# Tokens of the residual loaded tile by tile, and the first groups of the shift FFN placed among the attention's last units

### Which function is being tuned?

```python
x = L0_attn_x                                            # (8, 1024, 128)
x = _layernorm(x + _L0_attn_ref(x, ...))   # two windowed attentions (128 tokens, 16 heads of 8), fused, own layernorm
x = _layernorm(x + _L0_ffn_ref(x, ...))    # shift FFN
x = _layernorm(x + _L1_attn_ref(x, ...))   # causal linear attention
x = _layernorm(x + _L1_ffn_ref(x, ...))    # gated FFN, 128 -> 512 -> 512 -> 512 -> 128

# the shift FFN
x_prev = concatenate([zeros((B, 1, C)), x[:, :-1, :]], axis=1)
xr = mu_r * x + (1.0 - mu_r) * x_prev
xk = mu_k * x + (1.0 - mu_k) * x_prev
r = sigmoid(xr @ W_r.T)
k_act = square(relu(xk @ W_k.T))
out = r * (k_act @ W_v.T)
```

### What was edited?

- The first count holds eight loads (`projT`, `winT`, `bq`, `cst`, `fw`); `woutT`, `bout`, `gamma` and `beta` have a count of their own, `out_in`. PE projects after the first of the three constants, and makes the bias product behind the second projection.
- `xTw` has two buffers; each window's transposed tokens and its tile of X are loaded together, one window ahead. The loads of `w4` move from ACT's queue to SyncE's, behind window 3.
- The shift FFN's weights are scaled by DVE in window 1, and POOL's constants of the third stage are made in windows 0 to 3.
- The FFN's groups 0 and 1 are placed among the steps of windows 63 to 66 on every engine, and a group waits only for its own four tiles.

```diff
-        loads.append((cst[:], a["cst"]))
         projT = ...; winT = ...
+        bq = ...
+        loads.append((cst[:], a["cst"]))
+        fw = ...
+        first_loads, loads = loads, []
         woutT = ...; bout = ...; gamma = ...; beta = ...
-        first_loads, loads = loads, []
+        out_loads, loads = loads, []
...
         def _(sp):
-            sp.dma_start(xTw[:], xT_win[:, 0, :]).then_inc(xT_in, 16)
-            for b in range(BATCH):
-                sp.dma_start(X[:, ts, :], x_tok[:, ts, :]).then_inc(x_in, 16)
+            def window(w, i):
+                sp.dma_start(xTw[i][:], xT_win[:, bass.ds(w, 1), :]...).then_inc(xT_in, 16)
+                sp.dma_start(tile_of(X, w), x_tok[:, bass.ds(w, 1), :]...).then_inc(xT_in, 16)
+            window(0, 0)
+            for dst, src in out_loads[::2]:
+                sp.dma_start(dst, src).then_inc(out_in, 16)
             for dst, src in loads:
                 sp.dma_start(dst, src).then_inc(weights_in, 16)
-            with sp.Fori(1, TILES) as w:
-                sp.wait_ge(qkv_done, 2 * w)
-                sp.dma_start(xTw[:], ...).then_inc(xT_in, 16)
+            for w in (1, 2, 3):
+                sp.wait_ge(qkv_done, 2 * w - 1)
+                window(w, w % 2)
+            for dst, src in w4_loads:
+                sp.dma_start(dst, src).then_inc(w4_in, 16)
+            with sp.Fori(2, TILES // 2) as n:
+                for i in range(2):
+                    sp.wait_ge(qkv_done, 2 * (2 * n + i) - 1)
+                    window(2 * n + i, i)
...
         def _(pe):
-            pe.wait_ge(consts_ready, 2)
-            ...                                   # the bias product
-            pe.wait_ge(consts_ready, 3)
+            pe.wait_ge(consts_ready, 1)
+            def bias_product():                   # called in steps, behind project(1)
+                pe.wait_ge(consts_ready, 2)
+                ...
-            pe.wait_ge(x1_ready, TILES)
+            def shift_ffn_ahead(w, b):            # at the end of each step outside the loop
+                if w == TILES and b == 0:
+                    pe.wait_ge(weights_in, 16 * len(loads))
+                    pe.wait_ge(exp_done, 2 * UNITS)
+                    turn_x2(0)
+                if w == TILES and b == 1:
+                    turn_x2(1)
+                if w == TILES + 1 and b == 0:
+                    pe.wait_ge(f_wk, 1)
+                    shift_ffn(0, 0)
+                if w == TILES + 1 and b == 1:
+                    shift_ffn(1, 1)
...
         def _(act):
-            act.wait_ge(x1_ready, TILES)
             def stage_x(g, turned, ready):
+                if ready is f_xg:
+                    act.wait_ge(x1_ready, GT * (g + 1))
                 ...
+            def shift_ffn_ahead(w, b):
+                if w == TILES - 1 and b == 1:
+                    stage_x(0, f_tr, f_xg)
...
         def _(dve):
+            def shift_ffn_ahead(w, b):
+                if w == 1 and b == 1:
+                    shift_weights()
+                if w == TILES - 1 and b == 1:
+                    link(dve.memset(xs[0][:, 0:1], 0.0))
+                if w == TILES and b == 1:
+                    mix(0, 0)
+                if w == TILES + 1 and b == 1:
+                    group2(0, 0)
+                if w == TILES + 2 and b == 0:
+                    group2(1, 1)
-            dve.wait_ge(x1_ready, TILES)
...
         def _(pool):
+            def shift_ffn_ahead(w, b):
+                if 0 <= w < 4:
+                    linear_consts(2 * w + b)
+                if w == TILES + 2:
+                    norm2(b, b)
```

More of the change, by code:

```diff
@@ L187, in load @@
             return t
-        loads.append((cst[:], a["cst"]))
         projT = [load(f"projT{b}", [P, P], a[f"projT{b}"]) for b in range(2)]
         winT = [load(f"winT{b}", [P, 3 * P], a[f"winT{b}"]) for b in range(2)]
+        bq = [load(f"bq{b}", [P, 3], a[f"bcol{b}"]) for b in range(2)]
+        loads.append((cst[:], a["cst"]))
+        fw = load("fw", [P, 2], a["fusion"].partition_broadcast(P))
+        first_loads, loads = loads, []
         woutT = [load(f"woutT{b}", [P, P], a[f"woutT{b}"]) for b in range(2)]
-        bq = [load(f"bq{b}", [P, 3], a[f"bcol{b}"]) for b in range(2)]
         bout = [load(f"bout{b}", [P, P], a[f"bout{b}"].partition_broadcast(P)) for b in range(2)]
-        fw = load("fw", [P, 2], a["fusion"].partition_broadcast(P))
         gamma = load("gamma", [P, P], a["gamma"].partition_broadcast(P))
         beta = load("beta", [P, P], a["beta"].partition_broadcast(P))
-        first_loads, loads = loads, []
+        out_loads, loads = loads, []
         wrT = load("wrT", [P, P], a["wrT"])
@@ L222, in build @@
         s3 = load("s3", [P, 1], a["w3_s"])
-        first_in, weights_in, x_in, consts_ready = sem("first_in"), sem("weights_in"), sem("x_in"), sem("consts_ready")
+        first_in, weights_in, consts_ready = sem("first_in"), sem("weights_in"), sem("consts_ready")
+        out_in = sem("out_in")
         setup_pe, setup_act, setup_dve = sem("setup_pe"), sem("setup_act"), sem("setup_dve")
@@ L242, in build @@
         omu = sb("omu", [P, 2])
+        wk_now = sb("wk_now", [P, P])
+        wk_back = sb("wk_back", [P, P])
         halfs = sb("halfs", [P, 2, HC])
@@ L268, in build @@
             w4_loads.append((w4[:, cols].rearrange("p (c n) -> p c n", n=HIDDEN), a[n].rearrange("(c p) n -> p c n", p=P)))
-        xTw = st("xTw", [P, P])
+        xTw = [st(f"xTw{i}", [P, P]) for i in range(2)]
         qr = [st(f"qr{i}", [P, P], F32R) for i in range(RING)]
@@ L282, in build @@
         fused = st("fused", [P, P])
+        st1 = st("st1", [P, 2, 6])
         mv = st("mv", [P, GT, 2])
@@ L306, in build @@
         tmp = st("tmp", [P, GT * P])
-        wk_now = st("wk_now", [P, P])
-        wk_back = st("wk_back", [P, P])
         ka = st("ka", [P, GT * P])
@@ L356, in _ @@
                 sp.dma_start(dst, src).then_inc(first_in, 16)
[L357 to L360 removed]
+            def window(w, i):
+                sp.dma_start(xTw[i][:], xT_win[:, bass.ds(w, 1), :].rearrange("p a n -> p (a n)")).then_inc(xT_in, 16)
+                sp.dma_start(tile_of(X, w), x_tok[:, bass.ds(w, 1), :].rearrange("p a n -> p (a n)")).then_inc(xT_in, 16)
+            window(0, 0)
+            for dst, src in out_loads[::2]:
+                sp.dma_start(dst, src).then_inc(out_in, 16)
             for dst, src in loads:
                 sp.dma_start(dst, src).then_inc(weights_in, 16)
[L364 to L367 removed]
+            for w in (1, 2, 3):
[7 more added lines that the diff above has]
+                    window(2 * n + i, i)
             with sp.Fori(0, GROUPS) as g:
@@ L379, in _, with project @@
                 pe.matmul(psum[b][:, 0:3 * P], projT[b][:], winT[b][:], start=True, stop=True).then_inc(setup_pe, 1)
-            pe.wait_ge(consts_ready, 2)
-            for b in range(2):
-                mm = pe.matmul(psum[2][:, 0:P], bvx[b][:], wos[b][:], start=b == 0, stop=b == 1)
-            mm.then_inc(setup_pe, 1)
-            pe.wait_ge(consts_ready, 3)
-            def project(u, b):
+            pe.wait_ge(consts_ready, 1)
+            def bias_product():
+                pe.wait_ge(consts_ready, 2)
+                for b in range(2):
+                    mm = pe.matmul(psum[2][:, 0:P], bvx[b][:], wos[b][:], start=b == 0, stop=b == 1)
+                mm.then_inc(setup_pe, 1)
+            def project(u, b, i):
                 if b == 0:
-                    pe.wait_ge(xT_in, 8 * u + 16)
+                    pe.wait_ge(xT_in, 16 * u + 32)
                 wait(pe, q_ready, u)
                 wait(pe, v_ready, u)
-                pe.matmul(PJ[:, P:2 * P], wcT[b][:, P:2 * P], xTw[:], start=True, stop=True)
-                pe.matmul(PJ[:, 0:P], wcT[b][:, 0:P], xTw[:], start=True, stop=True)
-                pe.matmul(PJ[:, 2 * P:3 * P], xTw[:], wcT[b][:, 2 * P:3 * P], start=True, stop=True).then_inc(qkv_done, 1)
+                pe.matmul(PJ[:, P:2 * P], wcT[b][:, P:2 * P], xTw[i][:], start=True, stop=True)
+                pe.matmul(PJ[:, 0:P], wcT[b][:, 0:P], xTw[i][:], start=True, stop=True)
+                pe.matmul(PJ[:, 2 * P:3 * P], xTw[i][:], wcT[b][:, 2 * P:3 * P], start=True, stop=True).then_inc(qkv_done, 1)
             def max_scores(u, r, g):
@@ L469, in out_project @@
                 pe.matmul(Y, onT[2 * i + 1][:], wos[1][:], start=False, stop=True).then_inc(y_done, 1)
[L471 to L506, removed]
             K2, R2, V2, T2 = psum[0:4]
-            pe.wait_ge(weights_in, 16 * len(loads))
-            pe.wait_ge(x1_ready, TILES)
             def turn_x2(g):
@@ L536, in shift_ffn, with steps, maximum @@
                 mm.then_inc(f_v, 1)
[L538 to L541, removed]
+            def shift_ffn_ahead(w, b):
[10 more added lines that the diff above has]
+                    shift_ffn(1, 1)
+            def steps(w, i, c):
+                for b in range(2):
+                    u, r = 2 * w + b, 2 * i + b
```

(180 more changed lines are left out.)

### What does the profiler show before the change?

One profiled execution on the slowest core, in us unless ns is written; L12 is line 12 of the kernel. 1 busy time (PEld: TensorE's weight loads), 2 busy tenths in 40 slices (PEclk: granted clock), 3 DMA queues, 4 the chain that ended last, 5 costly groups with the idle time before them and its releaser, 6 DMA issues.

```text
span 1520.4 us, 42945 instructions
## 1 busy us (share of the span) xinstructions
PE 1397.3 (92%) x13530; PEld 988.7 (65%) x13530; DVE 1145.9 (75%) x2839; ACT 1080.2 (71%) x2411; POOL 925.4 (61%) x1422
## 2 busy tenths in 40 slices
PE   2999999999999999999596999999997999999996
PEld 1666666666666666666364566666665788888885
DVE  2688887888788888888597799999996565666564
ACT  1888888888888888888364456555555777777774
POOL 0266665656565656565787799999993344444443
PEclk9999999999999999999799899999998999999998
DMA  8000000000000000000000000000000000000000
GB/s 244 7 9 5 7 7 5 7 5 7 5 7 5 7 5 7 5 7 4 1 0 0 0 1 0 0 0 0 0 1 2 1 14 14 14 10 10 14 14 21
DMA packets 31928, 18.04 MB, mean 12 GB/s; under 512 B 2704, under 2 KB 30480, under 8 KB 31888
## 3 DMA queue, kind: packets, MB, share of 16 engines
q1 hardware_dynamic: 29008, 14.18, 3.4%
q10 hardware_dynamic: 2880, 3.35, 0.7%
HBM read 13.33 MB, written 4.19 MB: 12 GB/s over the span
## 4 chain that ended last, share of the span: by engine, by line
PE 65%; DVE 18%; issue 5%; POOL 5%; SPq 2%; POOLq 2%; ACT 2%; DVEq 1%; DMA 0%; ACTq 0%
PE bank L641 21%; PE bank L448 8%; PE bank L419 7%; PE bank L407 7%; DVE bank L1233 5%; DVE prod L1224 5%; PE bank L392 4%; PE bank L428 3%; DVE kvl L1214 3%; PE bank L437 3%; PE bank L412 2%; DVE mxT L1066 2%; PE bank L393 2%; PE bank L394 2%; POOL rs L1341 2%
## 5 line engine op out<-in xcount | busy, mean ns | idle before, releaser
L1060 DVE TENSOR_REDUCE m<-bank 128x4 f32<-128x512 f32 x512 | 329.0, 684 | 61.3 <-PE bank L407 52.8
L767 ACT ACTIVATE probs<-bank 128x1024 f32<-128x1024 f32 x256 | 248.2, 1021 | 41.6 <-PE bank L437 38.8
L1370 POOL TENSOR_TENSOR kx<-kT,cst 128x512 fp32r<-128x512 f32 x128 | 133.4, 1042 | 190.3 <-ACT kT L746 178.0
L749 ACT ACTIVATE qx<-bank,bqs,cst 128x128 f32<-128x128 f32 x512 | 194.2, 478 | 0.0
L1472 POOL TENSOR_TENSOR hal<-gated,hah 128x512 fp32r<-128x512 f32 x64 | 82.0, 1292 | 171.9 <-ACT hah L944 171.8
L448 PEld LDWEIGHTS bank<-probs,vz 128*32 128x32 f32 x4096 | 104.0, 109 | 97.5 <-DVE on L1075 52.0
L1436 POOL TENSOR_TENSOR kv<-va,phi 128x1152 f32<-128x1152 f32 x64 | 157.3, 2458 | 8.8 <-DVE phi L1207 8.8
L407 PE MATMUL bank<-kx,qr 32*128 32x512 f32 x512 | 137.4, 496 | 20.9 <-DVE mxT L1066 19.9
L419 PE MATMUL bank<-qx,kT 32*128 32x512 f32 x1024 | 155.1, 617 | 0.0
L953 ACT ACTIVATE hid<-bank,scol 128x512 f32<-128x512 f32 x128 | 88.5, 691 | 86.3 <-PE bank L641 86.1
L448 PE MATMUL bank<-probs,vz 128*32 128x128 f32 x4096 | 138.4, 276 | 1.5 <-DVE on L1075 1.5
(11 more groups left out here) (199 smaller groups left out, 3818.1 us busy)
## 6 DMA issues: line engine op xcount, KB each, us to landing
xTw<-in_xT SPq DMA_DIRECT2D x64, 64.0 KB, 1.8
X<-in_x SPq DMA_DIRECT2D x8, 512.0 KB, 10.2
out_y<-X SPq DMA_DIRECT2D x16, 256.0 KB, 2.3
w<-in_h1T ACTq DMA_DIRECT2D x1, 1024.0 KB, 10.5
w<-in_h2T ACTq DMA_DIRECT2D x1, 1024.0 KB, 13.7
cst<-in_cst SPq DMA_DIRECT2D x1, 392.0 KB, 3.7
w<-in_w3T ACTq DMA_DIRECT2D x1, 256.0 KB, 5.8
w<-in_w1T ACTq DMA_DIRECT2D x1, 256.0 KB, 6.1
```

Of the source, the lines that this page charges most:

```text
L749: last = act.activation(qx[r][:, j, :], PJ[:, 0:P], ACT.Identity, bias=bqs[b][:, j:j + 1], scale=cst[:, C_MQ + j:C_MQ + j + 1])
L767: act.activation(probs[b][:, 2 * half:2 * half + 2].rearrange("p g j q -> p (g j q)"), S[:, half * 1024:(half + 1) * 1024], ACT.Exp).then_ ...
L1060: dve.tensor_reduce(m32[b][:, g, 0:J], M[:, g % 2 * 512:(g % 2 + 1) * 512].rearrange("p (j k) -> p j k", k=P), AX.X, ALU.max, negate=True) ...
L1370: pool.tensor_tensor(kx[r][:], kT[r][:].unsqueeze(1).to_broadcast([P, J, P]), cst[:, C_MK:C_MK + J].unsqueeze(2).to_broadcast([P, J, P]), ...
```

### How fast was the old version?

| what | value |
|---|---|
| median of three runs | 1521.72 us |
| profiled execution, its own time | 1522.57 us |
| its span | 1520.4 us |
| PE busy | 1397.3 us (92%) |
| DVE busy | 1145.9 us (75%) |
| ACT busy | 1080.2 us (71%) |
| POOL busy | 925.4 us (61%) |
| mean granted TensorE clock | 0.982 |

### Faster or slower?

Change in run time: -1.7%.

The kernel after takes 1496.36 us (median of four runs, 1491.93 to 1498.97), the kernel before 1521.89 us (four runs, 1521.66 to 1522.55). The ratio is 0.9829 with a 95% interval of 0.9801 to 0.9856: 25.5 us less, where 22 were forecast. The range of 1492 to 1507 holds it.

The account below looks back on a forecast made before the run. The prediction took the start to be bound by loads and the passage to the shift FFN by the attention's last norms. It summed 14 + 10 - 2 = 22 us, 1521.7 - 22 = 1499.7, predicted 1499.5 us, range 1492 to 1507.

Parts of the forecast that it names:

- The start, forecast as 14 us: Kernel start: first projection 5.8 us earlier, second window's wait of 9.5 saved, bias product giving back about 1.2; together 14.
- "about 9" us: Kernel start: with eight loads under the first count, cst and fw should be in by about 9 us.
- 1.2 for the bias product: Kernel start: the bias product was to give back about 1.2 us of the saving.
- the second window's wait of 9.5 us: Kernel start: the second window, issued behind the first projection, should land before it is wanted, saving 9.5 us.
- The passage, forecast as 10 us: Passage to the shift FFN: first FFN norm directly behind the last inner norm, at about 749.5 us; 10 us saved.
- 2 for the last outer norm: Passage: the last outer norm, now between two FFN norms, takes some 2 us of the lead of about 11.
- The step that POOL sets the pace of the next groups: Behind the passage: norms take 4.8 us and zt has two buffers, so POOL paces the groups and the lead persists.
- The moved constants, forecast as 2 us lost: Attention: weight scaling, 3 us of DVE, moves into a full unit and the constants contend there; 2 us lost.
- The path to a slower kernel: Tail and first units: attention steps wait for FFN results, second window and w4 stall behind other loads; about 1526 us, slower 0.02.

### Why was the prediction right, and which terms were mis-sized?

The change took 1521.9 us to 1496.4, 25.5 less. The main cause is idle time at two places: PE waited for the first loads and for the second window at the start, and the attention's last norms left the other engines idle at the passage to the shift FFN (ACT waited 13.9 us). The two gains add within the spread of the runs: the start's loads alone took the kernel before from 1522.6 to 1506.6 us, and the passage with its moved constants alone to 1512.5, together 16.0 + 10.1 = 26.1 us; the whole change measured beside them took 1494.2, 28.4 less. Below, the lead is how much earlier than in the kernel before the same row stands in a trace; in the attention it is read from POOL's mask of keys, one row in each of 128 units.

**The start, forecast as 14 us, gave 17.7 in the trace.** The mechanism was right: a first count that waits only for what the first products need, and a second window that is issued behind the first projection. The mis-sized term is the arrival of the first loads, put at "about 9" us. They were complete at 6.2, so the first projection came at 10.2 and not at 13.5; it saved 9.1 instead of 5.8. Taking off 1.2 for the bias product was about right: with the second window's wait of 9.5 us gone the lead grew by 8.7. Making the changed kernel wait for all its first loads again, with the bias product back in front, cost 8.8 us of lead in the trace and gave 1500.6 us. Those loads are fourteen and not the thirteen that the forecast counts, which changes no term.

**The passage, forecast as 10 us, gave 11.8 at the first FFN norm and 12.2 at the next stage.** The mechanism was right: POOL's first FFN norm came directly behind the last inner norm of the attention. It was expected at 749.5 us by the old start's time; it came at 732.1 with a start that was 16.3 earlier by then, so at 748.4. The forecast's own terms, a lead of 10.8 less 2 for the last outer norm, give 8.8 and not the 10 that it counted. The mis-sized term is that 2. The outer norm takes 2.3 us of POOL (736.4 to 738.7) between the first two FFN norms, and the lead falls to 10.2 at the second, but at the third it is 11.7 again. From the start of the first FFN norm to the start of the third POOL took 10.6 us with the outer norm in it, and 10.5 in the kernel before without it: the first two norms last 4.2 and 3.9 us, where they lasted 4.8 and 5.0. DVE stood waiting for POOL in part of that time; that this is why POOL was faster is argued and not shown by a run. The step that POOL sets the pace of the next groups held for two of them: DVE waited for POOL 2.1 and 2.2 us before the sums of groups 2 and 3, and from group 4 on its sums follow each other every 4.7 us without such a wait, as in the kernel before. That the moved constants did not make this gain is shown: moved alone, with the shift FFN still behind all 64 tiles, the kernel took 1524.3 us against 1522.0, and POOL idled 14.2 us in front of its first FFN norm instead of 2.4.

**The moved constants, forecast as 2 us lost, cost 1.8 in one trace and 4.5 in another of the same kernel.** The step was right for the first and too small for the second, because it counted the waiting and not the clock. The reason is DVE's scaling of two weight matrices in window 1; POOL's constants by themselves cost nothing: with the scaling alone moved ahead of the first unit, nothing was lost between the third mask and the last (16.8 and 16.75 us of lead), and the kernel took 1490.9 us. In window 1 the two operations last 0.94 and 1.20 us instead of 0.29 and 0.28, with POOL at work beside them, on its mask and on one of its moved constants; the maxima wait behind them, PE idles 1.44 us, and in the second trace the granted clock then fell (0.70 and 0.62 on average in two stretches of 5 us). The Trainium skill, "SBUF — State Buffer", section "SBUF: two separate sides", says that GpSimd and some VectorE operations share a port pair as an exclusive lock, held for a whole instruction. By that rule, the trace agrees: the two operations end at 44.23 and 45.36 us, 0.1 us behind the two operations of POOL beside them (44.15 and 45.27).

**The path to a slower kernel** had two parts. A second window held up behind other loads did not occur: its load was issued at 11.9 us and its projection waited for nothing. Attention steps that stand behind FFN work in the tail did occur, and cost less than the overlap brought: POOL waited 2.4 us for statistics that DVE made behind the sums of FFN group 0, the last inner norm ended 11.5 us earlier than before and the last outer norm 7.5, where the start's lead alone is 16.3, and still the first FFN norm led by 28.2. The forecast's 1526 for that path is more than its own term gives (1521.7 + 2); with the constants alone moved the kernel took 1524.3.

The forecast sum was 14 + 10 - 2 = 22. The same terms read from the first trace of after are 17.7 + 12.2 - 1.4 = 28.5 at the first projection of the third stage (1.4, since the lead had risen by 0.4 between the third and the fifth mask before it lost 1.8), and from the second 18.3 + 12.2 - 4.6 = 25.9. The medians of the two sets of runs, 25.5 and 28.4 us less than before, are of the same size.

What stays open: the third stage was 1.5 to 2.6 us shorter from its first projection to its end in all seven traces of the change or a part of it than in the one trace of before, that with the start alone among them. No mechanism of the change reaches there, and no run tells what it is. The two runs of the change near 1498.5 us have no trace, so what made them some 4 us longer than the others is not known either.

### What carries over to other kernels?

Ask of every count at a kernel's start which of its loads the first product needs, and of every bulk load which small, urgent one stands behind it: here both were worth about 9 us each. At a passage between stages, the last stage's chain of small operations leaves the engines idle, and the next stage's first groups can run there if each waits for its own tiles only; the gain is the overlap, and an engine's preparatory work that already hid in a wait brings nothing when moved. Small work moved "into the shade" of a full stage must go where its engine idles, since a wait there costs its length and may cost the clock.

### What did the runs show of the hardware?

**The granted clock may fall after one short wait, and not in every execution.** Five traces have DVE's scaling in window 1, and in all five PE then waits 1.4 us for the maxima. In two of them (the first trace of the kernel after, and the kernel with the old first count) the clock stayed at its full level of 2.4 GHz, and 1.8 us of lead were lost in the units behind the wait. In three (the second trace of the kernel after, the passage alone, the constants alone) it fell to 1.2 GHz, and 4.5, 4.5 and 3.4 us were lost. Stretches of the kernel with the passage alone:

```profile
60.00:65.00 5.00, 3.18 (x48) 1.78 (x47) 4.86 (x14) 3.09 (x9) 2.16 (x2) 0.99 0.00 0
65.00:70.00 5.00, 5.00 (x41) 4.16 (x45) 2.61 (x8) 3.54 (x8) 1.13 (x2) 0.50 0.05 13
70.00:75.00 5.00, 5.00 (x76) 2.86 (x70) 2.50 (x5) 2.53 (x7) 2.43 (x2) 0.82 0.01 3
75.00:80.00 5.00, 5.00 (x82) 3.40 (x81) 4.38 (x13) 4.40 (x11) 2.62 (x6) 1.00 0.01 3
```

At the low level PE is busy all the time with half as many matmuls (41 against 82 in 5 us).

**At the very start the durations tell the level, and the column of the granted clock may not.** In the two traces of the kernel after, 14 matmul records take the same 4.14 us from 15 to 20 us, and the column reads 1.00 in the first and 0.50 in the second:

```profile
15.00:20.00 5.00, 4.14 (x14) 2.66 (x14) 2.29 (x5) 2.28 (x7) 1.04 (x1) 1.00 0.00 0
```

```profile
15.00:20.00 5.00, 4.14 (x14) 2.66 (x13) 2.84 (x5) 2.28 (x7) 1.04 (x1) 0.50 0.00 0
```

When the durations become short differs between executions, and it costs time. The kernel with the start alone and the kernel with the scaling moved ahead ran alike to 27.6 us; then the same eight matmuls took 2.48 us in the first and 1.34 in the second:

```profile
29.50 2.48 PE L430 MATMUL bank<-qx,kT 32*128 32x512 f32 x8
```

```profile
29.25 1.34 PE L431 MATMUL bank<-qx,kT 32*128 32x512 f32 x8
```

The first kept slow durations until 32.8 us and lost 1.1 us of lead there, the second until 28.1 and lost 0.2. The Trainium skill, "TensorE: Matmul & The Clock Gate", section "What's actually happening", says that the number of slow matmuls at the start differs between runs of one kernel. The traces agree: in the kernel after, the first projection's two matmuls on the first weight matrix took 0.79 us in the first trace and 0.49 in the second.

**A small operation's time depends on its neighbour.** The scaling of 128 x 128 values on DVE took 0.28 and 0.29 us with POOL idle, and 0.94 and 1.20 us with POOL at work, ending each time 0.1 us behind POOL's own operation.
